# Reordering four engine queues in a fused state-space mixer and FFN kernel

**Profiler page.** The page is one execution under the profiler, slowest core; times in us unless marked ns, Lnnn a source line. Parts: engine busy times, 40 slices in busy tenths (PEclk is TensorE's granted clock), DMA queues, the critical chain, the costliest instruction groups (busy, mean ns, idle before and its releaser), DMA issues.

```text
span 305.5 us, 7706 instructions; the slowest of 8 cores (301.8 to 305.5 us)
## 1 busy us (share of the span) xinstructions
PE 293.6 (96%) x2292; PEld 261.3 (86%) x2292; DVE 241.9 (79%) x536; ACT 248.5 (81%) x437; POOL 248.8 (81%) x138
## 2 busy tenths in 40 slices
PE   5999999899989799999999999999999999999995
PEld 5899897798969689799898989889898989889785
DVE  3599699988593699758887497968888797878986
ACT  2658949999659997999789996999689996899432
POOL 3575589696999909999499968999699977999591
PEclk9999999999999999999999999999999999999999
DMA  6989999999999798939999399977997299800001
GB/s 164 310 221 319 216 268 330 336 326 289 289 341 352 257 326 273 350 141 276 315 311 352 101 291 330 321 291 235 297 362 280 103 282 327 296 31 1 2 3 34
DMA packets 19768, 75.98 MB, mean 249 GB/s; under 512 B 2320, under 2 KB 3472, under 8 KB 18448
## 3 DMA queue, kind: packets, MB, share of 16 engines
q1 hardware_dynamic: 17856, 64.41, 65.1%
q0 software_dynamic: 1728, 11.01, 12.3%
q10 hardware_dynamic: 144, 0.07, 0.1%
HBM read 75.15 MB, written 0.33 MB: 247 GB/s over the span
## 4 chain that ended last, share of the span: by engine, by line
PE 73%; DMA 10%; DVE 7%; issue 5%; ACT 4%; DVEq 0%; ACTq 0%; SPq 0%
PE p_x L1185 24%; PE p_o L1219 10%; PE p_g L1205 10%; DMA w_raw<-in_w_items 8%; PE p_y L1304 4%; PE p_y L1295 3%; PE p_bc L1165 3%; PE p_bc L1168 3%; PE p_bc L1322 3%; PE p_bc L1334 2%; PE p_t L1260 2%; PE p_t_prev L1260 2%; DVE x_conv L810 2%; PE p_t L1268 1%; DVE decay L844 1%
## 5 line engine op out<-in xcount | busy, mean ns | idle before, releaser
L427 POOL TENSOR_TENSOR w_lo<-w_raw,w_hi 128x1024 fp32r<-128x1024 f32 (+1 forms) x95 | 223.8, 2388 | 10.3 <-DVE decay L825 6.4
L541 ACT ACTIVATE w_hi<-w_raw 128x1024 fp32r<-128x1024 f32 (+1 forms) x94 | 94.9, 1047 | 10.7 <-DMA w_raw<-in_w_items 6.7
L810 DVE SCALAR_TENSOR_TENSOR x_conv<-p_x,param_cols,x_conv 128x255 f32<-128x255 f32 (+2 forms) x192 | 77.5, 473 | 7.6 <-ACT x_conv L555 7.2
L1185 PE MATMUL p_x<-xn_hi,w_hi 128*128 128x256 f32 x256 | 75.1, 293 | 1.4 <-DVE x_conv L810 1.4
L1185 PE MATMUL p_x<-xn_hi,w_lo 128*128 128x256 f32 x256 | 72.4, 283 | 0.0
L1185 PE MATMUL p_x<-xn_lo,w_hi 128*128 128x256 f32 x256 | 72.3, 282 | 0.0
L1185 PEld LDWEIGHTS p_x<-xn_hi,w_hi 128*128 128x128 f32 x256 | 48.8, 191 | 2.7 <-issue 1.8
L1185 PEld LDWEIGHTS p_x<-xn_lo,w_hi 128*128 128x128 f32 x256 | 49.0, 192 | 0.3 <-issue 0.2
L1185 PEld LDWEIGHTS p_x<-xn_hi,w_lo 128*128 128x128 f32 x256 | 48.9, 191 | 0.0
L555 ACT ACTIVATE x_conv<-p_x,param_cols 128x256 f32<-128x256 f32 x64 | 32.4, 555 | 4.9 <-PE p_x L1185 4.5
L604 ACT ACTIVATE decay<-decay,dt_by_token 128x128 f32<-128x128 f32 x104 | 31.8, 392 | 0.1
(11 more groups left out here) (207 smaller groups left out, 595.1 us busy)
## 6 DMA issues: line engine op xcount, KB each, us to landing
w_raw<-in_w_items SPq DMA_DIRECT2D x104, 512.0 KB, 14.4
decay<-cum_rows_dram SPq DMA_DIRECT2D x7, 1024.0 KB, 7.5
ffn_w<-in_gate_t POOLq DMA_DIRECT2D x4, 896.0 KB, 12.0
ffn_w<-in_up_t POOLq DMA_DIRECT2D x4, 896.0 KB, 12.1
ffn_w<-in_down_t POOLq DMA_DIRECT2D x3, 1024.0 KB, 11.2
ffn_scale<-in_gate_s SPq DMA_DIRECT2D x4, 224.0 KB, 20.2
x_tok<-in_x SPq DMA_DIRECT2D x2, 256.0 KB, 3.4
ffn_w<-in_down_t POOLq DMA_DIRECT2D x1, 512.0 KB, 10.8
```

The lines of the kernel that those rows point to most:

```text
L427: pool.tensor_tensor(lo_ring[n % NRING][:, cs], raw(n)[:, cs], hi_of(n)[:, cs].bitcast(F32), ALU.subtract).then_inc(lo_pool, 1)
L541: act.activation(hi_of(n)[:, cs], raw(n)[:, cs], ACT.Copy).then_inc(hi_act, 1)
L810: dve.scalar_tensor_tensor(dst[:, s:], src[:, 0:n - s], cw[:, col, TAPS - 1 - s:TAPS - s], dst[:, s:], ALU.mult, ALU.add).then_inc(taps, 1)
L1185: last = pe.matmul(bank[:, t * T:(t + 1) * T], w[:, ks], a[:, k, :], start=k == 0 and m == 0, stop=k == KH - 1 and m == 2)
```

**Old kernel.**

| what | value |
|---|---|
| median of 3 runs | 306.42 us (306.29 to 308.49) |
| profiled execution, its own time | 307.02 us |
| its span (slowest core, core 4) | 305.5 us |
| spans of the other cores | 301.8 to 304.2 us |
| TensorE busy | 293.6 us (96%) |
| VectorE, ScalarE, GpSimd busy | 241.9, 248.5, 248.8 us |
| granted TensorE clock | 1.00 |

**Task.**

```python
xn = layernorm(x)                                  # x: (4, 256, 512)
zxbcdt = xn @ in_proj_w.T                          # gate 8192, x 8192, B and C 8*128 each, dt 128
xBC = silu(causal_conv4(xBC) + conv_b)
dt = softplus(dt + dt_bias)
# selective state space: 128 heads of 64, 8 groups of B and C, decay exp(cumsum(-exp(A_log) * dt))
y = ssm(x * dt, A * dt, B, C) + D * x
y = y * silu(gate)
y = y * rsqrt(mean(y * y over a group of 1024) + 1e-5) * norm_w
s = y @ out_proj_w.T
g = silu(((silu(xn @ gate_w.T) * (xn @ up_w.T)) @ down_w.T))   # ternary weights with scales, FF = 1792
out = x + s * g
```

**Patch.** On VectorE the decayed gram of unit 0 goes ahead of that unit's two x times dt products and the skip product. On ScalarE the highs of items 12 and 13 go ahead of a SiLU, and in every even step from 4 on the first tap of the x block goes ahead of the second high. GpSimd issues its FFN transfers at other places of its queue. SyncE's down scale row is issued in step 9 and no longer in step 4.

```diff
--- before.py
+++ after.py
@@ -393,7 +393,7 @@
                 decay_rows(1)
                 gate_scale(1)
                 for s in range(1, UNITS):
-                    if s == 4:
+                    if s == 9:
                         sp.dma_start(down_row[:, :], down_s.partition_broadcast(P)).then_inc(down_row_in, 16)
                     ahead = [n for n in step_items(s + 1) if n >= NRING + AHEAD]
                     if s == 1:
@@ -492,13 +492,13 @@
                 low(12)
                 low(13)
                 low(14)
-                ffn_load(1)
                 for s in range(2, UNITS - 1):
                     b, c = s - 1, s - 2
                     ahead = step_items(s + 1)
                     if s % 2 == 0:
                         if s == 2:
                             low(ahead[0])
+                            ffn_load(1)
                             decayed(b)
                         for n in ahead[s == 2:6]:
                             low(n)
@@ -506,12 +506,17 @@
                     else:
                         for n in ahead[0:2]:
                             low(n)
+                        if s == 3:
+                            ffn_load(2)
+                        else:
+                            ffn_loads(s)
                         decayed(s)
                         y_rstd(c // 2)
+                        for n in ahead[2:5]:
+                            low(n)
                         if s == 3:
-                            ffn_load(2)
-                        ffn_loads(s)
-                        for n in ahead[2:7]:
+                            ffn_loads(s)
+                        for n in ahead[5:7]:
                             low(n)
                 gates, outs, last = step_items(UNITS)[0:2], step_items(UNITS)[2:4], step_items(UNITS + 1)
                 for n in gates:
@@ -707,10 +712,10 @@
                 silu_conv(block_of(1, 0))
                 high(11)
                 first_tap(BLOCKS)
+                high(12)
+                high(13)
                 silu_conv(block_of(1, 1))
-                high(12)
                 first_tap(block_of(2, 0))
-                high(13)
                 high(14)
                 silu_conv(BLOCKS)
                 squares(0)
@@ -730,9 +735,11 @@
                     if s % 2 == 0:
                         silu_conv(block_of(b, 1))
                         first_tap(BLOCKS * (a // 2))
-                        for n in ahead[0:2]:
+                        for n in ahead[0:1]:
                             high(n)
                         first_tap(block_of(a, 0))
+                        for n in ahead[1:2]:
+                            high(n)
                         silu_conv(BLOCKS * (a // 2))
                         squares(c)
                         for n in ahead[2:3]:
@@ -1065,10 +1072,10 @@
                 low(7)
                 conv(block_of(1, 0))
                 grams(0)
+                decayed_gram(0)
                 x_dt_prev(0)
                 x_dt_own(0)
                 skip(0)
-                decayed_gram(0)
                 scale_prev(0)
                 add_skip(0)
                 conv(block_of(1, 1))
```

**Estimate beforehand.** TensorE was taken to bound the kernel, with only gaps before 115 us winnable. Terms of 1.26, 1.2 and 0.1 us, about 2.5 us, came off 306.42 us; likeliest 304.1 us, range 302.6 to 306.1 us.

**Effect.** New time over old: 0.989, so faster.

The kernel after took 303.74 us (median of 6 runs) against 308.12 us for the kernel before, which over six runs lay between 306.29 and 308.49 us. The ratio is 0.989, 95% interval 0.9855 to 0.9925: 1.1% faster; the two medians alone give 0.986, near the lower end of that interval. In the profiled execution the eight cores had spans of 300.2 to 302.1 us; before they had 301.8 to 305.5 us. So two things moved: the typical (median) core went from 302.5 to 300.6 us, and the core that was 3.0 us behind it is now 1.5 us behind.

What follows compares the result with a forecast made beforehand.

Steps and rivals of the forecast that it cites:

- only its gaps before 115 us can be won: TensorE, never idle at full granted clock from 115 to 287 us, can win back only earlier gaps.
- The slowest core counts: Cores differ in how their transfers land; the slowest counts, so 304.1 us likeliest, range 302.6 to 306.1 us.
- TensorE's wait of 1.26 us for VectorE's y_lo in step 4: Idle ahead of a transpose into p_t; the tap, able to start about 2.5 us earlier, covers all 1.26 us.
- Late transfers are relieved by 0.8 MB: In step 5, scale row and second FFN load get out of the way, giving back 1.2 of 1.86 us.
- The early highs, the decayed gram and the FFN loads in waits: Mostly shorten waits of GpSimd and ScalarE that TensorE does not feel; about 0.1 us.
- the idle time of step 3 stays: VectorE is nearly full in steps 2 and 3, so idle time there stays, but for about 0.1 us.
- The sum, 2.5 us: Whole kernel: 1.26 + 1.2 + 0.1, about 2.5 us, off 306.42 us.
- a change within 1%: Outcome for the whole kernel's time, given chance 0.67; faster by over 1% had 0.28, slower 0.05.
- The feared collision of the late FFN load in step 6: Second FFN load collides with step 6 weight transfers, next high waits, the 1.86 us wait grows: 306.8 us; no separate chance.

**Why the prediction had the time right and three of its reasons wrong.**

The main cause of the gain is one line: the transfer of the down scale row, one row of 2 KB read for all 128 partitions, is no longer issued in step 4, at 60 us, ahead of that step's weight items. Moved alone it gave a ratio of 0.9934 (0.9904 to 0.9965), and its slowest core came from 304.7 to 302.7 us. With all changes but this one the ratio was 0.9992 (0.9965 to 1.0019), and the slowest of the eight cores was 2.5 us above the middle one, where it is 1.4 us in the changed kernel. (That was on another chip, on which the changed kernel itself was not run.) The row and the FFN transfers moved together gave 0.992 (0.9881 to 0.9959), and the whole change 0.989 (0.9855 to 0.9925). The reordered VectorE and ScalarE work lets the typical core finish sooner, but a gain in the time from it is not shown.

- **TensorE is the bound, and only its gaps before 115 us can be won.** Right. On the core read most closely (core 4) TensorE was busy without a gap from 115 to 287 us before and from 115 to 285 us after, with a granted clock of 1.00 in both, and from the fourth unit on the steps of all cores are alike before and after within 0.02 us.
- **The slowest core counts, and cores differ by their transfers.** Right, and more so than was thought. Moving the highs and the decayed gram alone made the middle core 1.3 us faster and the kernel not at all (ratio 1.0018).
- **TensorE's wait of 1.26 us for VectorE's y_lo in step 4 goes because the first tap of the convolution stands ahead of a late high.** The wait went, but not by the tap: with only the transfers moved and the tap at its old place no core waited there over 0.3 us, and the tap moved alone gave 0.9995 (0.9956 to 1.0035). It only helps if the second high is the late one. With the scale row back in step 4 it was the first, late by 3.61 us, and TensorE waited 3.25 us in spite of the tap.
- **Late transfers are relieved by 0.8 MB, mostly the second FFN load, worth 1.2 us.** The direction was right, but the parts were weighed by their bytes, and this is the main step that failed. The FFN loads of 896 KB moved alone gave 0.9999 (0.9966 to 1.0031); the row of 256 KB gave the gain. Before, the weight items behind the row needed 21 to 24 us to land (the median of a core) on four cores of eight. With the row alone moved away they needed 10 to 15 us on all eight, and in the changed kernel 14 to 20 us, which was nearly always in time.
- **The early highs, the decayed gram and the FFN loads in waits shorten only waits that TensorE does not feel, and the idle time of step 3 stays, as VectorE is nearly full there.** Wrong as to the step. TensorE's wait of 1.18 us in step 3 went on seven of eight cores. The cause was not how busy VectorE was but that the first of its eight exponents took 2.9 us in place of 0.27, held by GpSimd's low of item 15. GpSimd, about 3 us ahead, was out of the way on four cores, and the eight took 1.65 us in place of 4.25; on the other four they took 1.95 to 3.85 us. Shifting that low back into their way by one wait made them 3.54 us and brought 0.76 us of idle time back. The effect is real, up to 1.3 us of a step, but it did not set the time: with that wait the changed kernel took 303.3 us, no more than without. The slowest core of the changed kernel was the one where the low was late, at 51.36 us: its exponents took 3.85 us and TensorE idled 1.08 us. So for the slowest core "the idle time of step 3 stays" came true, for another reason than the one given.
- **The sum, 2.5 us, and 304.1 us.** Measured were 303.74 us, and 1.1% of 308.12 us or 3.4 us by the ratio (4.4 us between the medians). That the time came so close is in part luck: the sum was taken off 306.42 us, the median of three runs, where six gave 308.12 us. (306.42 less 2.5 is also 303.9 and not 304.1.) And a change within 1% had been held the likeliest, while the interval of the ratio reaches from 0.75% to 1.45%. On the core that the forecast was read from, the span fell by 5.0 us, from 305.5 to 300.5. Of these TensorE's waits for y_lo in steps 4 and 5 were 3.1 us, where 2.46 had been granted, and the rest 1.9 us, where 0.1 had been granted. But another core is the slowest now, at 302.1 us, so from slowest to slowest it was 3.4 us.
- **The feared collision of the late FFN load in step 6** did not come in the profiled run of the changed kernel. Between 75 and 130 us ScalarE's longest wait for a transfer was 1.01 us, at 93.94 us on one core, and from 94 to 154 us TensorE had no wait of 0.3 us or more on any core.

What stays open is why a broadcast row does this. A plain transfer of the same size and place left a core more than 1 us above the middle one in 1 of 24 runs, where the kernel before had one in 13 of 34 on the same chips, and the weight items behind it landed after 19.0 us at most (the median of a core), where with the row it was 23.9 to 24.8 us. That points to its form, with ratios (0.9985 and 0.9984) too near 1 to settle it.

**What to carry to other kernels.**

Where the metric is the slowest core, look at how far it stands above the middle one before weighing a saving: a gain of the typical core can be invisible under a core that is late for another reason. Here 1.3 us less on the middle core alone left the ratio at 1.0018 (0.9984 to 1.0051). Test a small broadcast transfer that shares a queue with the stream of a stage with busy DMA engines by issuing it where the stream has slack, even if its bytes are few; here 256 KB were worth more than 896 KB. And where one of several equal instructions of VectorE is ten times as long as the rest, look at what GpSimd was doing, not at VectorE's load.

**What the runs showed of the hardware.**

With a row of 2 KB read for 128 partitions in the queue, a core's DMA engines can be busy and yet move less. Before, the row was issued at 60 us and landed at 75 to 77 us on cores 0, 2, 4 and 7, which became the late ones of the pairs. Between 70 and 78 us these four moved 249 to 278 GB/s with their engines 95 to 98% busy; the other four, where the row had landed by 72.2 us, moved 318 to 350 GB/s, and after the change, without the row there, all eight moved 314 to 344. With the row put back into the kernel after, four cores again moved 252 to 274 GB/s with engines 96 to 98% busy; with the plain transfer in its place all eight cores of both profiled runs moved 284 to 337. In the view of windows the last two columns are the DMA share and GB/s; core 4 before, core 5 before and core 4 after:

```profile
70.00:78.00 8.00, 8.00 (x53) 6.97 (x52) 6.78 (x9) 7.82 (x17) 5.56 (x6) 1.00 0.97 269
70.00:78.00 8.00, 8.00 (x53) 6.97 (x52) 6.96 (x10) 7.95 (x17) 5.57 (x6) 1.00 1.01 341
70.00:78.00 8.00, 8.00 (x73) 7.11 (x73) 6.33 (x11) 8.00 (x17) 5.39 (x5) 1.00 1.02 314
```

At its new place the row was issued on core 4 at 137.7 us and landed 20.1 us later, at 157.8 us. Ahead of its landing the engines were 99% busy at 168 GB/s; in the same stretch of the kernel before, without the row, they moved 320 GB/s:

```profile
152.00:157.00 5.00, 5.00 (x32) 4.42 (x32) 4.42 (x13) 4.79 (x12) 5.00 (x3) 1.00 0.99 168
```

```profile
152.00:157.00 5.00, 5.00 (x65) 4.80 (x64) 4.36 (x13) 4.16 (x8) 5.00 (x3) 1.00 1.02 320
```

The row is not enough for this by itself. In the last 5 us ahead of its landing all eight cores of the kernel after moved 154 to 198 GB/s, but with the row moved alone three cores moved 354 to 377 GB/s there and five 237 to 284. What else it takes is not shown.

Of neighbouring cores (0 and 1, 2 and 3, 4 and 5, 6 and 7) one of every pair landed its weight items later than the other in the profiled runs: 21.0 and 12.5, 22.3 and 15.5, 24.3 and 13.1, 12.9 and 21.0 us before. Which of the two it is changes from one profiled run to the next. Without the row the same pairs had 11.3 and 14.9, 10.4 and 14.5, 14.7 and 10.7, 10.0 and 14.1 us. The Trainium skill, "HBM Reference", section "Specifications (TRN2)", says that the two cores of a domain share its bandwidth; the trace fits that sharing, and adds that it need not be even over 8 us (269 GB/s on core 4 beside 341 on core 5, above).

An instruction of VectorE can be held for the whole of a GpSimd instruction: 2.9 us in place of 0.27 us. On core 4 before it had started at 51.45 us, ahead of the low (51.83 us) that it waited for, while GpSimd was issuing a transfer (51.24 to 51.81 us); the first exponent took 2.88 to 2.90 us on all eight cores. With that issue moved away and the low already running it took 2.28 to 2.31 us. So starting ahead of the GpSimd operation was no protection here, where GpSimd was in a transfer issue at the start.

TensorE's granted clock can fall after an idle stretch and make the late core later. With the row put back, TensorE of one core waited for 3.25 us, until 88.76 us; its granted clock was 0.57 from 90 to 94 us and 1.00 again from 94 to 100 us. With only the FFN transfers moved, after a wait of 3.06 us on one core, it was 0.50 between 90 and 92 us, the lower of its two levels, 1.2 GHz in place of 2.4. The waits of 1.26 and 1.86 us on core 4 of the kernel before had no such effect: the granted clock was 1.00 in both stretches.
